# The softmax shift as a bias column of ScalarE's exponential instead of a third maximum row in the score matmul

### Which function is being tuned?

```python
def _L0_attn_ref(x, W_attn, W_out, b_out):
    ...
    qg = q.reshape(B, N_KV, GROUP, L, D_K)
    scores = jnp.einsum('bkgqd,bkld->bkgql', qg, k) / D_K ** 0.5
    probs = jax.nn.softmax(scores, axis=-1)
    ctx = jnp.einsum('bkgql,bkle->bkgqe', probs, v)
    ctx = ctx.reshape(B, N_HEADS, L, D_V).transpose(0, 2, 1, 3).reshape(B, L, N_HEADS * D_V)
    return ctx @ W_out + b_out
...
x = L0_attn_x
x = x + _L0_attn_ref(_layernorm(x, axis=-1), L0_attn_W_attn, L0_attn_W_out, L0_attn_b_out)
x = x + _L0_ffn_ref(_layernorm(x, axis=-1), L0_ffn_w1, L0_ffn_w2, L0_ffn_w3)
```

### What was edited?

The maximum tile `MP` has two columns instead of three, so the score matmul contracts 98 rows instead of 99, and the transposes and copies of the maximum move two rows. The constant is set once in a column `SH` of one element per partition, and ScalarE's exponential adds it as its bias.

```diff
--- before.py
+++ after.py
@@ -24,7 +24,7 @@
 STEPS = NT // 2
 KROWS = 6 * DK
 MROW = KROWS
-MPARTS = 3
+MPARTS = 2
 QROWS = KROWS + MPARTS
 SHIFT = 8.3125
 ACCW = 2 * DV + 1
@@ -65,6 +65,7 @@
         AB = sb("AB", [P, 2, 512], fp32)
         NM = sb("NM", [P, 4], fp32)
         MP = sb("MP", [P, 4, 32], bf16)
+        SH = sb("SH", [P, 1], fp32)
         MPT = sb("MPT", [P, 4, 32], bf16)
         EV = sb("EV", [P, 4, ACCW], fp32)
         CS = sb("CS", [P, 4, DV], fp32)
@@ -374,7 +375,7 @@
             nc.gpsimd.memset(VP[:, :, :, DV:DV + 1], 1.0).then_inc(cst_set, 1)
             nc.gpsimd.memset(MP[:, :, :], 0.0).then_inc(cst_set, 1)
             pool.wait_ge(cst_set, 2)
-            nc.gpsimd.memset(MP[:, :, MPARTS - 1:MPARTS], SHIFT).then_inc(cst_set, 1)
+            nc.gpsimd.memset(SH[:, :], SHIFT).then_inc(cst_set, 1)
             pool.wait_ge(cst_set, 3)
             nc.gpsimd.memset(KA[MROW:MROW + MPARTS, :], 1.0).then_inc(k_ones, 1)
             pool.wait_ge(k_ones, 1)
@@ -559,11 +560,13 @@
 
                 for s in range(STEPS):
                     t = STEPS * b + s
+                    if t == 0:
+                        act.wait_ge(cst_set, 3)
                     act.wait_ge(s_ready, t + 1)
                     if t >= 4:
                         act.wait_ge(pv_done, t - 3)
                     nc.scalar.activation(PF[:, s % 4, :].rearrange("p (k n) -> p k n", k=2),
-                                         SCO[:, 2 * (s % 2):2 * (s % 2) + 2, :], ACT.Exp).then_inc(e_done, 1)
+                                         SCO[:, 2 * (s % 2):2 * (s % 2) + 2, :], ACT.Exp, bias=SH[:, 0:1]).then_inc(e_done, 1)
                     if s == 1 and b >= 1:
                         take_out(b - 1)
                     g = PAIRS * (b + 2) + s - 1
```

### What did one profiled run look like?

The page is one execution under the profiler, slowest core; times in us unless marked ns, Lnnn a source line. Parts: engine busy times, 40 slices in busy tenths (PEclk is TensorE's granted clock), DMA queues, the critical chain, the costliest instruction groups (busy, mean ns, idle before and its releaser), DMA issues.

```text
span 1153.3 us, 29895 instructions
## 1 busy us (share of the span) xinstructions
PE 1103.2 (96%) x11322; PEld 785.9 (68%) x11322; DVE 1022.0 (89%) x2291; ACT 899.6 (78%) x1239; POOL 534.8 (46%) x566
## 2 busy tenths in 40 slices
PE   4869999999999999999999999999999999788998
PEld 2527777777777777777777777777777776577654
DVE  5778999999999999999999999999999998868764
ACT  5468888888888888888888888888888889532442
POOL 3645555555555555555555555555555554640000
PEclk9989999999999999999999999999999999999999
DMA  6341111223220000000000000000000000000001
GB/s 189 102 122 34 28 34 34 36 38 39 54 68 27 2 2 2 2 2 16 2 2 2 2 2 2 1 3 2 2 2 2 2 2 2 2 1 1 1 24 51
DMA packets 24052, 27.15 MB, mean 24 GB/s; under 512 B 6628, under 2 KB 21156, under 8 KB 23588
## 3 DMA queue, kind: packets, MB, share of 16 engines
q1 hardware_dynamic: 23908, 25.24, 9.3%
HBM read 18.22 MB, written 6.82 MB: 22 GB/s over the span
## 4 chain that ended last, share of the span: by engine, by line
PE 87%; DVE 5%; ACT 4%; issue 2%; POOL 1%; DMA 0%; DVEq 0%; ACTq 0%; POOLq 0%
PE PS L1083 39%; PE PS L1074 19%; PE PS L1060 10%; PE PS L1050 9%; PE PS L1252 4%; PE PS L1214 2%; PE PS L1265 2%; PE PS L1203 1%; DVE KA L774 1%; ACT PF L478 1%; DVE PR L822 1%; ACT PF L565 1%; PE PS L1023 0%; ACT AB L541 0%; DVE AB L730 0%
## 5 line engine op out<-in xcount | busy, mean ns | idle before, releaser
L434 POOL TENSOR_TENSOR PR<-PF 128x448 f16<-128x448 f32 (+1 forms) x512 | 482.4, 942 | 447.6 <-DVE PR L822 447.6
L1083 PE MATMUL PS<-VP,PF 128*128 128x129 f16 x4096 | 560.5, 220 | 5.4 <-POOL PR L434 5.1
L1083 PE MATMUL PS<-VP,PR 128*128 128x129 f16 x4096 | 557.8, 220 | 0.0
L565 ACT ACTIVATE PF<-PS 128x1024 f32<-128x1024 f32 x512 | 524.0, 1024 | 6.3 <-PE PS L1074 6.2
L822 DVE TENSOR_TENSOR PR<-PF 128x576 f16<-128x576 f32 (+1 forms) x512 | 450.2, 880 | 47.0 <-ACT PF L565 46.0
L1083 PEld LDWEIGHTS PS<-VP,PR 128*128 128x128 f16 x4096 | 400.4, 98 | 104.0 <-issue 0.3
L1083 PEld LDWEIGHTS PS<-VP,PF 128*128 128x128 bf16 x4096 | 400.4, 98 | 63.1 <-POOL PR L434 9.9
L541 ACT ACTIVATE AB<-PS 128x512 f32<-128x512 f32 x512 | 306.9, 600 | 99.4 <-DVE MX L730 73.2
L730 DVE CUSTOM_DVE_ANT_0 AB<-PS,AB 128x512 f32<-128x512 f32 x512 | 348.2, 681 | 14.0 <-PE PS L1060 5.9
L1074 PE MATMUL PS<-QC,KA 99*128 99x512 bf16 x1024 | 305.9, 379 | 4.8 <-ACT PF L565 3.9
L1050 PE MATMUL PS<-KB,QC 96*128 96x512 bf16 x256 | 98.8, 386 | 9.1 <-DMA KB<-uv_parts 3.9
(11 more groups left out here) (122 smaller groups left out, 725.8 us busy)
## 6 DMA issues: line engine op xcount, KB each, us to landing
QC<-MPT SPq DMA_DIRECT2D x252, 0.8 KB
q_parts<-PT SPq DMA_DIRECT2D x8, 384.0 KB, 3.4
QC<-q_parts SPq DMA_DIRECT2D x24, 128.0 KB, 4.6
XS<-x_dram SPq DMA_DIRECT2D x4, 512.0 KB, 6.1
out_dram<-XS SPq DMA_DIRECT2D x16, 128.0 KB, 1.7
QC<-q_parts SPq DMA_DIRECT2D x48, 32.0 KB, 1.9
QC<-q_parts SPq DMA_DIRECT2D x24, 64.0 KB, 2.8
KA<-k_parts SPq DMA_DIRECT2D x6, 192.0 KB, 4.0
```

Of the source, the lines that this page charges most:

```text
L434: nc.gpsimd.tensor_tensor(PR[:, s % 4, 0:width], PF[:, s % 4, 0:width], PHI[:, s % 4, 0:width], ALU.subtract).then_inc(r_pool, 1)
L565: nc.scalar.activation(PF[:, s % 4, :].rearrange("p (k n) -> p k n", k=2), SCO[:, 2 * (s % 2):2 * (s % 2) + 2, :], ACT.Exp).then_inc(e_don ...
L1083: last = nc.tensor.matmul(ACC[:, i, :], p[:, s % 4, col:col + P], VP[:, 2 * s + k, kv_of(b), 0:ACCW], start=(s == 0 and k == 0 and i % 2 = ...
```

### What were the times without the change?

| | |
|---|---|
| median of 3 runs | 1155.18 us (1154.84 to 1155.5) |
| the profiled execution | 1155.11 us, its span 1153.3 us |
| TensorE busy | 1103.2 us (96%) |
| VectorE busy | 1022.0 us (89%) |
| ScalarE busy | 899.6 us (78%) |
| GpSimd busy | 534.8 us (46%) |
| chain that ended last, by engine | PE 87%, DVE 5%, ACT 4% |
| of it the exponential, ACT PF L565 | 1% |
| of it the scores, PE PS L1074 | 19% |

### What was predicted before the run?

The prediction took TensorE to set the pace, with the longer exponential costing time only where already on the chain: 1155.2 + 1.0 = 1156.2 us, with a range from 1154.7 to 1160.0 us.

### Did it help?

The edit hardly moved the run time (+0.41%).

| | before | after |
|---|---|---|
| median, each of 13 runs | 1154.22 us (1152.9 to 1155.5) | 1159.98 us (1156.8 to 1160.9) |
| ratio to before | | 1.0041, 95% interval 1.0030 to 1.0051 |
| the profiled execution, and its span | 1155.11, 1153.3 us | 1156.93, 1155.2 us |
| ScalarE busy | 899.6 us (78%) | 942.7 us (82%) |
| median distance of the accumulator copies, a block of 8 steps | 14.35 us | 14.44 us |

The kernel became slower by 0.41%, which is 4.7 us of 1154.22. By the medians it is 5.8 us, but that says too much: the 13 runs after the change fall into two groups, six of 1156.8 to 1158.3 us and seven of 1160.0 to 1160.9 us, and the median is the lowest of the upper group. The median lies within the stated range of 1154.7 to 1160.0 us by 0.02 us, but the loss is outside the 0.2% that I called likeliest.

The account below looks back on a forecast made before the run.

Parts of the forecast that it names:

- the stated range: Whole kernel: the time was predicted to lie from 1154.7 to 1160.0 us, around 1156.2 us.
- the 0.2% that I called likeliest: Whole kernel: a time within 0.2% of before was given a chance of 0.71.
- The removed row gives nothing: Score matmul on TensorE: 98 rows take about 379 ns, as 99 rows do, so TensorE gains nothing.
- The column costs about 87 ns: Exponential on ScalarE: a bias column lengthens each from 1024 to about 1111 ns, 512 times, 45 us of ScalarE's time.
- ScalarE has room for it: ScalarE between 200 and 500 us: some 168 exponentials add 15 us, 279 in all, still under 300.
- The tightest hand-off: Third step of a block, exponential to next scores: 0.28 us of slack, less weight load and semaphore, against 0.09 us; should hold.
- TensorE sets the pace: Eight steps of each of 64 blocks: TensorE is the limit, busy 300.00 of 300 us between 200 and 500 us.
- About eleven exponentials on the chain, 1.0 us: Exponentials already on the chain, 1% of the span, about 11: only these pay, 11 x 0.087 = 1.0 us.
- The way to the other side: Exponential to next scores does not hold: 62 blocks lose about 0.1 us each, 1162 us; slower by over 0.2% had chance 0.25.
- The transposes by DMA carry two rows for three: Transposes of the maximum: they move two rows instead of three, off the path.

### Why was the prediction right in its parts and wrong in its likeliest case?

The main cause: the bias column makes each exponential 87 ns longer (1024 to 1111 ns), and the third of the eight exponentials of each block lies on a closed chain through ScalarE, VectorE and TensorE that already set the block's length. A block grew by 0.084 us (14.357 to 14.441 us). In the 62 of the 64 blocks in which estimates for later blocks are made, that is 62 x 0.084 = 5.2 us; the ratio of 1.0041 is 4.7 us, and the medians lie 5.8 us apart (1154.22 to 1159.98 us). With the column on the third exponential alone the kernel took the whole loss (ratio 1.0048, interval 1.0034 to 1.0062); with it on the seven others alone it took none (1.0004, 0.9995 to 1.0013).

- **The removed row gives nothing: right.** The prediction argued from 99 and 96 rows taking 379 and 386 ns. With 98 rows the score matmul takes 380 ns, and the rows changed alone, without the bias, gave 1.0006 (0.9995 to 1.0017).
- **The column costs about 87 ns: right.** The prediction took it from a 512-column activation with a scale column (687 ns) against one without an operand (600 ns). It measured 87 ns. The page ScalarE: Activation LUTs of the Trainium skill (section What ACT_TABLE_LOAD costs) gives about 93 ns for each such pointer operand; the measured 87 ns is close to it and is what counts here.
- **ScalarE has room for it: right, and not the question.** 279 us busy of 300 were forecast, 275.78 measured. The column on 448 of the 512 exponentials, all but the third of each block, left the block at 14.360 us against 14.357.
- **The tightest hand-off is the one from the third exponential to the next scores, with 0.28 us of slack, so TensorE does not wait: this step failed.** The exponential was the right one, but I followed only one of its two ways on. Those scores never waited: after the change they start 0.06 us behind the product ahead of them. The other way goes over VectorE. It first makes the low half of this exponential's result and only then takes a maximum over a tile of scores for a later block's estimate, and TensorE's next tile for that estimate waits for this maximum. There the maximum ended at 607.32 us and the tile started at 607.37 us, before any change. The slack was already zero, and TensorE was waiting about 0.07 us in each block; afterwards it waits 0.16 us. VectorE's idle 0.63 us ahead of its low part was in the trace, marked as released by the exponential. An engine that idles there and elsewhere in the block at most 0.1 us at a time is the sign that this exponential sets its pace.
- **TensorE sets the pace, as it is busy 300.00 us of 300: read too literally.** A matmul of 129 columns is recorded as 0.22 us while the next starts 0.055 us later. A wait of up to some 0.16 us fits under that record. The changed kernel with that tile of TensorE moved behind the products in six of the eight steps ran a block in 14.233 us, 0.12 us less than the kernel before (14.357), though TensorE had as many matmuls to do. Its waits behind products add up to 0.015 us a block, against 0.12 us in the kernel before and 0.21 us in the changed one.
- **About eleven exponentials on the chain, 1.0 us: the mis-sized term.** It was 5.2 us. The page's chain put nearly all of the block on TensorE and only 1% on the exponential. But the chain steps from a matmul to the matmul ahead of it where no idle time is seen. The real number was about 62 more, one for each block.
- **The way to the other side, that the hand-off to the next scores does not hold, 0.1 us in each of 62 blocks and 1162 us: right in size and in its kind, a wait of TensorE once a block, with the wrong hand-off.** It was 0.084 us a block. (1155.2 + 62 x 0.1 is 1161.4, not 1162.) I gave slower a chance of 0.25 where the trace already held signs for more.
- **The range of 1154.7 to 1160.0 us: it held by luck.** The median of 1159.98 us lies inside by 0.02 us, and the sum behind the forecast, 1156.2 us, rested on the step that failed.
- **"The transposes by DMA carry two rows for three": loosely put.** VectorE makes the transpose, and the DMA moves its result, 0.5 KB for 0.8. It changed nothing that the runs show.

The tail of the kernel and its start stay unsettled at the level of 1 to 2 us: ScalarE's first copy of the accumulator came at 101.4 us before and at 99.2 us after, each in one profiled execution, and I did not trace this to a cause. Nor did I find why the 13 runs after the change fall into two groups some 3 us apart.

### What carries over to other kernels?

A busy share of 100% on a pipelined engine is no proof that it never waits: compare the distances of the starts, period by period, and look for the one distance that is longer than its like. To price a longer instruction, follow each of its consumers to the engine that sets the pace, not only the nearest, and count how many of its instances lie on a chain that closes on itself; here it was one in eight, and it was paid in full each time. If VectorE runs behind, try an instruction of TensorE that waits for it behind the matmuls that are ready, in every step and not in one: here one step gave nothing (14.449 us a block against 14.441) and all six gave 14.233 us.

### What did the runs show of the hardware that I had not expected?

- A two-input VectorE instruction of only four columns took 860 ns when it started 0.11 us behind the start of a GpSimd instruction of 0.93 us, and 248 ns when it started 0.72 us behind it. It ended 0.04 us behind GpSimd both times. Moving one VectorE instruction by a place in its order brought this about, and a block took 0.52 us more, the kernel 1190.5 us in all.
- The operand adds to the distance of starts as well as to the duration: the absolute value behind the third exponential starts 0.91 us behind it before (604.89 to 605.80 us) and 1.00 us after (605.85 to 606.85 us).
